# Selective-scan loops of a two-layer decoder: part of the product of the states with C moves to GpSimd, and the product with B waits for less

## The chip, the core and the metric

The kernel runs on one core of a Trainium2 chip. The metric is the time of one execution of the whole program on the device, in microseconds (us), as the median of several runs. In the text PE is TensorE, DVE is VectorE, ACT is ScalarE, POOL is GpSimd and SP is SyncE, whose queue here issues the loads.

## What is computed

The reference is a decoder of two layers over `x` (8 batches x 256 positions x 256 features): a selective scan, a recurrent cross block and a quantized gated MLP in the first layer, then self attention, cross attention and a mixture of experts. The change touches the selective scan of the first layer alone, which runs beside the recurrence of the cross block:

```python
# selective scan; delta, xp: 512 channels; A: 512 x 16 states; B_t, C_t: 16 states
def step(h, inp):
    x_t, dt_t, B_t, C_t = inp
    A_bar = 1.0 + A[None] * dt_t[..., None]
    B_bar = B_t[:, None, :] * dt_t[..., None]
    h = A_bar * h + B_bar * x_t[..., None]
    y_t = jnp.sum(C_t[:, None, :] * h, axis=-1)
...
# recurrence of the cross block ("the chain"), one step for each position
inp = retained @ Wi.T + bi
gate = sigmoid(inp @ Wg.T + bg)
blended = gate * state + (1.0 - gate) * inp
state = tanh(blended @ A.T + inp @ Bm.T)
```

## The kernel before

**Chunks and loops.** The 256 positions are cut into four chunks of 64. In chunk s the scan loop has 64 steps, one for each pair of a state n (16) and a block of 128 channels (4). A step works on all 8 batches x 64 positions at once, as tiles of 128 partitions x 512 elements. In chunks 1 to 3 each scan step also carries one step of the chain for the chunk before it; chunk 0 has scan steps alone, and behind chunk 3 a fifth loop has chain steps alone. The loops are written as 8 steps a trip (`u`), 8 trips (`i`), with `j = 8 * i + u`. Between two loops lies a stretch of products, norms and softplus (some 60 us) that prepares the next chunk.

**One scan step.**
- ACT (L692, L697, L721) writes the decays `abar` into two PSUM banks, halves of 4 batches each, copies the carried state into column 0 of `dbx`, and saves the last state.
- POOL (L1709, the "drive") writes `dbx[:, u % 2] = um * B`, 128x512, from SBUF to SBUF.
- DVE runs two scans (L1177, `tensor_tensor_scan`, 4 batches each) with the decays from PSUM and `dbx` from SBUF into `hh[:, u % 2]`, and then the product `hc[:, u % 2] = hh * C` (L1185, 128x512, both inputs in SBUF).
- PE adds `hc` into the bank `ybank[u % 4]` by a product with the identity (L1823), in 32-bit, two instructions.

**One chain step** (chunks 1 to 3). DVE makes `gsf` and `gs2[:, 0]` (L1160, L1161, 128x16) from the last tanh and after them, one product L1185 later, `gs2[:, 1]` (L1154, `second_half`). PE multiplies `gs2[:, 0]` with three parts of the matrix (L1798), runs one wide filler product (L1807), multiplies `gs2[:, 1]` (L1798), adds the stateless part of the next step (L1791) and comes then to L1823. ACT takes the tanh (L707, L709).

**DVE's order** in a step of chunks 1 to 3 is written by hand: L1154, scan, scan, L1160, L1161, L1185, and L1154 of the next step. All of L1154, L1160, L1161 and L1185 have two inputs in SBUF; a scan has one in PSUM.

**What sets when a drive starts.** Drive j waits until scan j-2 is done (`scans`; `dbx` has two buffers). It waits besides, in chunks 1 to 3, for the L1154 that stands just ahead of the scans of step j-1 (`gs_ready`), and in chunk 0 for the product L1185 of step j-2 (`hc_ready`), after which the scans of step j-1 begin. For the first step of each group of four it waits for the rows of B and C (`bc_loaded`), which SP loads (L566) into one of two halves of `bc`, once the products L1185 that read that half are done. The semaphores `scans`, `hc_ready` and `hc_used` begin at 2, 5 and 2, so that the waits of the first steps fall through.

Of the kernel before, what the change touches and what calls it, by code (L numbers as in the profile page):

```python
# [21 lines left out]
NS = 16  # L22
# [12 lines left out]
ROOT = float(0x5F3759DF)  # L35
TINY = 1e-5
SOFT = 2.5
GSC = 1024.0


# [107 lines left out]
def build_program(nc, dr):  # L148
    ctx = ExitStack()
    with ctx:  # L150
# [6 lines left out]
        def sem(name):  # L157
            return ctx.enter_context(nc.semaphore(name))
# [175 lines left out]
        scan_seen = sem("scan_seen")  # L334
        h_saved = sem("h_saved")
        hc_ready = sem("hc_ready")
        h_in = sem("h_in")
        hc_used = sem("hc_used")
        gs_first = sem("gs_first")
# [104 lines left out]
        def btc(ap):  # L444

            return ap.rearrange("p (b t) -> p b t", b=B)
# [78 lines left out]
        def _(sp):  # L525
# [21 lines left out]
            for s in range(NCH + 1):  # L547
                if s < NCH:

                    if s + 1 < NCH:  # L550
                        if s:
                            sp.wait_ge(zs_ready, s)
                            sp.wait_ge(x1_ready, s)
                        sp.dma_start(xTc[:, (s + 1) % 2], dr["xT"][:, s + 1]).then_inc(in_xT[(s + 1) % 2], 16)
                        sp.dma_start(xtk[:, (s + 1) % 2], dr["x_tok"][s + 1]).then_inc(in_xtk[(s + 1) % 2], 16)

                    sp.wait_ge(xd_ready, s + 1)
                    sp.dma_start(dr["bcd"][s], xd[DTR:96, :]).then_inc(bc_stored, 16)
                    sp.wait_ge(bc_stored, 16 * (s + 1))
                    src = dr["bcd"][s].rearrange("(a n) t -> n a t", a=2)  # L560

                    def load_rows(i):
                        for u in range(2):

                            sp.wait_ge(hc_ready, 4 * (NS * s + 2 * i + u) + 1)
                            sp.dma_start(bc[:, u], src[bass.ds(2 * i + u, 1)].broadcast_to([P, 2, CC]))\  # L566
                              .then_inc(bc_loaded[u], 16)

                    load_rows(0)
                if s >= 2:  # L570
                    move_x2(s - 2)
                if s < NCH:
                    with sp.Fori(1, NS // 2) as i:
                        load_rows(i)
# [441 lines left out]
        def _(dve):  # L1016
            own = Own(dve, dve_own)
            dve.sem_inc(scans, 2)
            dve.sem_inc(hc_ready, 5)
            dve.sem_inc(gs_ready, 1)  # L1020

            def link(ins):
# [127 lines left out]
            for s in range(NCH + 1):  # L1150
# [12 lines left out]
                def scan_steps(i, last):  # L1163
                    for u in range(8):
# [5 lines left out]
                        dve.wait_ge(drive_done, jj + 1)  # L1170
                        dve.wait_ge(h_in, jj + 1)
                        dve.wait_ge(h_saved, jj + 1)
                        for h, done in enumerate((half_scans, scans)):
                            q = slice(4 * h, 4 * h + 4)
                            if h:
                                dve.wait_ge(abar_ready, 2 * jj + 2)
                            dve.tensor_tensor_scan(hh[:, u % 2, q].rearrange("p b t -> p (b t)"),  # L1177
                                                   abar[h][:, :, :].rearrange("p b t -> p (b t)"),
                                                   dbx[:, u % 2, q].rearrange("p b t -> p (b t)"), 0.0,
                                                   ALU.mult, ALU.add).then_inc(done, 1)  # L1180
                        if s and not (last and u == 7):
                            chain_input(j + 1, u + 1)
                        dve.wait_ge(scans, jj + 3)
                        dve.wait_ge(hc_used, jj + 1)
                        dve.tensor_tensor(btc(hc[:, u % 2, :]), hh[:, u % 2, :, 1:], btc(bc[:, u // 4, 1, :]),  # L1185
                                          ALU.mult).then_inc(hc_ready, 1)

                def chain_steps(i, last):
# [503 lines left out]
        def _(pool):  # L1692
# [3 lines left out]
            pool.iota(x_row[:, :, D:D + 1].bitcast(I32), [[P, 16], [1, 1]], base=0, channel_multiplier=1)  # L1696
            pool.iota(empty[:, D:D + 1].bitcast(I32), [[1, 1]], base=2 * T, channel_multiplier=1).then_inc(counted, 1)
            for s in range(NCH):
                def drives(i):
                    for u in range(8):  # L1700
                        j = 8 * i + u
                        if u % 4 == 0:
                            pool.wait_ge(bc_loaded[u // 4], 16 * ((NS // 2) * s + i + 1))
                        pool.wait_ge(scans, 64 * s + j + 1)
                        if s:
                            pool.wait_ge(gs_ready, 64 * (s - 1) + j + 1)
                        else:
                            pool.wait_ge(hc_ready, j + 4)
                        pool.tensor_tensor(dbx[:, u % 2, :, 1:], btc(um[:, u % 4, :]), btc(bc[:, u // 4, 0, :]),  # L1709
                                           ALU.mult).then_inc(drive_done, 1)  # L1710

                pool.wait_ge(dt_ready, s + 1)
                with pool.Fori(0, NS // 2) as i:
                    drives(i)

            pool.wait_ge(front_done, 1)
            pool.wait_ge(emptied, 16)
# [16 lines left out]
        def _(pe):  # L1734
# [47 lines left out]
            for s in range(NCH + 1):  # L1782
# [34 lines left out]
                def scan_steps(i, last):  # L1817
                    for u in range(8):
                        j = 8 * i + u
                        if s and not (last and u == 7):  # L1820
                            chain_step(j + 1, u + 1, not (last and u == 6))
                        pe.wait_ge(hc_ready, 64 * s + j + 6)
                        pe.matmul(ybank[u % 4][:, :], ident[:, :], hc[:, u % 2, :], start=False, stop=True,  # L1823
                                  skip_group_check=True).then_inc(hc_used, 1)

# [510 lines left out]
```

## Time and profile before

| what | value |
|---|---|
| median of 3 runs | 2123.62 us (2121.47 to 2129.29) |
| the profiled execution | 2127.94 us, of which the span of the trace 2126.1 |
| PE busy | 1785.8 us (84% of the span) |
| DVE busy | 1556.4 us (73%) |
| ACT busy | 956.1 us (45%) |
| POOL busy | 363.2 us (17%), of which drives L1709 324.9 us |
| scans L1177 | 512, 327.1 us |
| products with C, L1185 | 256, 174.8 us |
| products into ybank, L1823 | 512 instructions, 306.1 us |

The span counts from the first instruction of the trace to the last. A row of the timeline gives the start in us, the duration in us, the engine, the line of the kernel, the operation, output <- inputs with their shapes, and the count of instructions that are merged; behind it in brackets the idle time of the engine before it and who ended that. A duration on DVE and POOL reaches to the last write, so that the next instruction of the engine begins a little before it ends; the distance from start to start is what one instruction costs its engine. A row of busy times gives the stretch, its length, and for PE, PEld (loads of weights), DVE, ACT and POOL the busy us with the count of instructions, then the granted clock of TensorE as a share of 2.4 GHz, the share of the DMA engines and GB/s.

### The profile page before, as it was taken

To read this page: it belongs to the slowest core of one execution; us is meant where nothing else is said; L and a number is where in the kernel's file an instruction comes from. 1 tells how busy PE (TensorE), PEld (TensorE's weight loads), DVE (VectorE), ACT (ScalarE), POOL (GpSimd) and SP (SyncE) were. 2 spreads that over 40 slices of the span, in tenths; PEclk is the share of its full clock that TensorE was granted. 3 is DMA by queue.
4 is the path that set the end of the run, shared out by engine and by line. 5 is a ranking of instruction groups with operands and counts; after the bars stand their busy time and mean duration, and the time that the engine had idled before them with its cause. 6 is when DMAs were issued, how large, how long until landed. Compare 5 with 4: busy or idle time off the path is not lost.

```text
span 2126.1 us, 43681 instructions
## 1 busy us (share of the span) xinstructions
PE 1785.8 (84%) x12838; PEld 1083.5 (51%) x12838; DVE 1556.4 (73%) x4779; ACT 956.1 (45%) x3219; POOL 363.2 (17%) x302
## 2 busy tenths in 40 slices
PE   6667999999989986846558878988999999985995
PEld 2113454455545543623335555555666666654884
DVE  5997999699779964468856777774566666652776
ACT  3553566366536632225535544543455544531221
POOL 1660455055315520000000000000000000020111
PEclk9889999999999996568859988789999999997998
DMA  4221121122112201038000000000000000013320
GB/s 188 65 67 41 33 64 42 46 55 59 30 32 62 64 13 70 0 129 179 0 0 1 1 0 0 0 1 6 6 6 6 5 6 5 1 35 124 108 79 9
DMA packets 46539, 87.31 MB, mean 41 GB/s; under 512 B 8206, under 2 KB 24463, under 8 KB 43728
## 3 DMA queue, kind: packets, MB, share of 16 engines
q1 hardware_dynamic: 44592, 81.73, 13.4%
q0 software_dynamic: 1824, 4.21, 0.6%
q8 instruction: 45, 0.74, 0.1%
q14 instruction: 78, 0.64, 0.1%
HBM read 70.15 MB, written 14.46 MB: 40 GB/s over the span
## 4 chain that ended last, share of the span: by engine, by line
PE 62%; DVE 21%; issue 8%; ACT 6%; DMA 1%; DVEq 1%; SPq 1%; ACTq 0%; POOL 0%; POOLq 0%
PE gbank L1738 26%; PE ybank L1823 9%; PE cbank L1798 8%; PE ybank L1738 4%; DVE scan_out L1177 3%; PE cbank L2106 3%; ACT gbank L692 2%; PE cbank L2014 2%; PE ybank L2095 2%; PE cbank L1807 2%; PE cbank L1791 2%; PE gbank L2030 1%; DVE a_e L1420 1%; PE ybank L2002 1%; DVE hs L1368 1%
## 5 line engine op out<-in xcount | busy, mean ns | idle before, releaser
L1709 POOL TENSOR_TENSOR dbx<-um,bc 128x512 f32<-128x512 f32 x256 | 324.9, 1269 | 437.2 <-DVEq L1093 202.2
L1823 PE MATMUL ybank<-scan_out,ident 128*128 128x512 f32 x512 | 306.1, 683 | 40.9 <-DVE scan_out L1185 40.2
L1177 DVE TENSOR_TENSOR_SCAN scan_out<-gbank,dbx 128x260 f32<-128x260 f32 x512 | 327.1, 678 | 3.2 <-POOL dbx L1709 1.3
L692 ACT ACTIVATE gbank<-ee,a_coef 128x256 f32<-128x256 f32 x512 | 244.4, 477 | 71.0 <-DVE scan_out L1177 52.2
L1798 PEld LDWEIGHTS cbank<-gs,a_part 128*128 128x128 bf16 x5120 | 162.9, 98 | 220.9 <-DVE gs L1161 159.5
L1798 PE MATMUL cbank<-gs,a_part 128*128 128x8 f16 x5120 | 200.5, 168 | 29.2 <-DVE gs L1161 26.9
L1721 POOL DMA_INDIRECT moved<-x_row,r_desti x16 | 15.9, 996 | 1151.6 <-issue 1125.0
L1185 DVE TENSOR_TENSOR scan_out<-scan_out,bc 128x512 f32<-128x512 f32 x256 | 174.8, 683 | 2.3
L707 ACT ACTIVATE s_cur<-cbank 128x16 f32<-128x16 f32 x256 | 46.9, 183 | 212.5 <-PE cbank L1798 212.5
L1823 PEld LDWEIGHTS ybank<-scan_out,ident 128*128 128x128 f32 x512 | 79.6, 196 | 111.2 <-DVE scan_out L1185 107.8
L843 ACT ACTIVATE x_e<-ybank,x_nm 128x256 f32<-128x256 f32 x256 | 117.5, 479 | 18.8 <-DVE x_nm L1406 12.2
L2014 PE MATMUL cbank<-ident,a_e 128*128 128x128 f32 x384 | 71.1, 333 | 46.8 <-DVE a_e L1420 46.5
L1160 DVE TENSOR_TENSOR gsf<-work,s_cur 128x16 f32<-128x16 f32 x256 | 59.6, 233 | 65.1 <-ACT s_cur L707 52.3
L843 ACT ACTIVATE a_e<-ybank,a_nm 128x128 f32<-128x128 f32 (+1 forms) x256 | 103.8, 423 | 7.3 <-DVE a_nm L1406 5.1
L1406 DVE TENSOR_REDUCE x_nm<-ybank 128x2 f32<-128x512 f32 x128 | 82.0, 683 | 18.2 <-PE ybank L2095 18.2
L1406 DVE TENSOR_REDUCE a_nm<-ybank 128x1 f32<-128x128 f32 (+1 forms) x256 | 73.3, 349 | 21.4 <-PE ybank L2005 21.4
L1791 PE MATMUL cbank<-pparts,identb 128*128 (+1 forms) x768 | 80.2, 180 | 9.7 <-DVEq L1281 8.8
L2014 PEld LDWEIGHTS cbank<-ident,a_e 128*128 128x128 f32 x384 | 53.2, 168 | 61.6 <-issue 44.7
L1738 PE MATMUL ybank<-m_xT,w 128*128 128x256 f32 x352 | 80.1, 386 | 0.7 <-ACT m_xT L992 0.7
L1791 PEld LDWEIGHTS cbank<-pparts,identb 128*128 128x128 bf16 x768 | 62.0, 102 | 35.4 <-issue 19.1
L2106 PE MATMUL cbank<-ident,x_e 128*128 128x128 f32 x512 | 68.9, 278 | 11.9 <-DVE x_e L1420 11.9
L1738 PE MATMUL gbank<-w_o,m_hT 128*128 128x256 f32 x352 | 77.9, 380 | 0.9 <-ACT m_hT L999 0.9
(291 smaller groups left out, 3466.8 us busy)
## 6 DMA issues: line engine op xcount, KB each, us to landing
bc<-bcd SPq DMA_DIRECT2D x64, 512.0 KB, 4.8
w<-in_w SPq DMA_DIRECT2D x11, 1024.0 KB, 5.0
moved<-empty SPq DMA_DIRECT2D x1, 8995.0 KB, 45.8
m_xs<-moved SPq DMA_DIRECT2D x11, 257.0 KB, 2.9
xTc<-in_xT SPq DMA_DIRECT2D x4, 512.0 KB, 4.6
ctxT<-in_ctxT SPq DMA_DIRECT2D x1, 2048.0 KB, 13.7
xtk<-in_x_tok SPq DMA_DIRECT2D x4, 512.0 KB, 9.8
x_row<-x2c SPq DMA_DIRECT2D x32, 64.0 KB, 2.1
```

What stands on the lines that cost most here:

```text
L692: act.activation(abar[h][:, :, 1:], btc(ee[:, u % 4, :])[:, 4 * h:4 * h + 4, :], ACT.Identity, scale=a_coef[:, bass.ds(j, 1)], bias=1.0).t ...
L843: ins = act.activation(w["e"][:, n % 4, lo:hi], banks[n % 4][:, lo:hi], ACT.Exp, bias=w["nm"][:, n, h:h + 1], accum_out=w["sm"][:, n, h:h ...
L1177: dve.tensor_tensor_scan(hh[:, u % 2, q].rearrange("p b t -> p (b t)"), abar[h][:, :, :].rearrange("p b t -> p (b t)"), dbx[:, u % 2, q].r ...
L1185: dve.tensor_tensor(btc(hc[:, u % 2, :]), hh[:, u % 2, :, 1:], btc(bc[:, u // 4, 1, :]), ALU.mult).then_inc(hc_ready, 1)
L1406: ins = dve.tensor_reduce(out, scores, AX.X, ALU.max, negate=True)
L1709: pool.tensor_tensor(dbx[:, u % 2, :, 1:], btc(um[:, u % 4, :]), btc(bc[:, u // 4, 0, :]), ALU.mult).then_inc(drive_done, 1)
L1738: ins = pe.matmul(out, lhs, rhs, start=start and q == 0, stop=stop and q == n - 1, skip_group_check=skip)
L1791: pe.matmul(cbank[u % 2][:, 0:16], identb[:, :], pparts[:, bass.ds(j, 1), q, :].rearrange("p o c -> p (o c)"), start=q == 0, stop=False, s ...
L1798: ins = pe.matmul(cbank[u % 2][:, m * B:(m + 1) * B], a_parts[a][:, k, m * P:(m + 1) * P], gs2[:, g, k * B:(k + 1) * B], start=False, stop ...
L1823: pe.matmul(ybank[u % 4][:, :], ident[:, :], hc[:, u % 2, :], start=False, stop=True, skip_group_check=True).then_inc(hc_used, 1)
L2014: ins = pe.transpose(banks[4 + n % 2][:, c], w["e"][:, n % 4, c], ident[:, :])
L2106: ins = pe.transpose(banks[4 + n % 2][:, kt * S + h * P:kt * S + (h + 1) * P], w["e"][:, n % 4, h * S + kt * P:h * S + (kt + 1) * P], iden ...
```

## The change

POOL takes the last two of the eight batches (`BV = 6` stay on DVE) of the product with C, as an instruction of its own (`rest`, 128x128) with a semaphore of its own, `hc_rest`. DVE's L1185 keeps six batches (128x384). POOL's order becomes: drive 0, and then for each step j drive j+1 and rest j. The drive keeps its waits for `bc_loaded` and for scan j-2; those for `gs_ready` and `hc_ready` are gone. The rest waits for its own scan j and for a free `hc` buffer. Those that waited for `hc_ready` alone wait for `hc_rest` too: PE ahead of L1823, SP ahead of the loads of `bc`, and DVE, which must not scan into `hh` before the rest of two steps earlier has read it.

```diff
--- before.py
+++ after.py
@@ -35,6 +35,7 @@
 ROOT = float(0x5F3759DF)
 TINY = 1e-5
 SOFT = 2.5
+BV = 6
 GSC = 1024.0
 
 
@@ -334,6 +335,7 @@
         scan_seen = sem("scan_seen")
         h_saved = sem("h_saved")
         hc_ready = sem("hc_ready")
+        hc_rest = sem("hc_rest")
         h_in = sem("h_in")
         hc_used = sem("hc_used")
         gs_first = sem("gs_first")
@@ -563,6 +565,7 @@
                         for u in range(2):
 
                             sp.wait_ge(hc_ready, 4 * (NS * s + 2 * i + u) + 1)
+                            sp.wait_ge(hc_rest, 4 * (NS * s + 2 * i + u) + 1)
                             sp.dma_start(bc[:, u], src[bass.ds(2 * i + u, 1)].broadcast_to([P, 2, CC]))\
                               .then_inc(bc_loaded[u], 16)
 
@@ -1017,6 +1020,7 @@
             own = Own(dve, dve_own)
             dve.sem_inc(scans, 2)
             dve.sem_inc(hc_ready, 5)
+            dve.sem_inc(hc_rest, 5)
             dve.sem_inc(gs_ready, 1)
 
             def link(ins):
@@ -1170,6 +1174,7 @@
                         dve.wait_ge(drive_done, jj + 1)
                         dve.wait_ge(h_in, jj + 1)
                         dve.wait_ge(h_saved, jj + 1)
+                        dve.wait_ge(hc_rest, jj + 4)
                         for h, done in enumerate((half_scans, scans)):
                             q = slice(4 * h, 4 * h + 4)
                             if h:
@@ -1182,7 +1187,7 @@
                             chain_input(j + 1, u + 1)
                         dve.wait_ge(scans, jj + 3)
                         dve.wait_ge(hc_used, jj + 1)
-                        dve.tensor_tensor(btc(hc[:, u % 2, :]), hh[:, u % 2, :, 1:], btc(bc[:, u // 4, 1, :]),
+                        dve.tensor_tensor(btc(hc[:, u % 2, :])[:, 0:BV], hh[:, u % 2, 0:BV, 1:], btc(bc[:, u // 4, 1, :])[:, 0:BV],
                                           ALU.mult).then_inc(hc_ready, 1)
 
                 def chain_steps(i, last):
@@ -1696,22 +1701,31 @@
             pool.iota(x_row[:, :, D:D + 1].bitcast(I32), [[P, 16], [1, 1]], base=0, channel_multiplier=1)
             pool.iota(empty[:, D:D + 1].bitcast(I32), [[1, 1]], base=2 * T, channel_multiplier=1).then_inc(counted, 1)
             for s in range(NCH):
-                def drives(i):
+                def drive(i, u, j):
+                    if u % 4 == 0:
+                        pool.wait_ge(bc_loaded[u // 4], 16 * ((NS // 2) * s + i + 1))
+                    pool.wait_ge(scans, 64 * s + j + 1)
+                    pool.tensor_tensor(dbx[:, u % 2, :, 1:], btc(um[:, u % 4, :]), btc(bc[:, u // 4, 0, :]),
+                                       ALU.mult).then_inc(drive_done, 1)
+
+                def rest(i, u, j):
+                    pool.wait_ge(scans, 64 * s + j + 3)
+                    pool.wait_ge(hc_used, 64 * s + j + 1)
+                    pool.tensor_tensor(btc(hc[:, u % 2, :])[:, BV:], hh[:, u % 2, BV:, 1:], btc(bc[:, u // 4, 1, :])[:, BV:],
+                                       ALU.mult).then_inc(hc_rest, 1)
+
+                def works(i, last):
                     for u in range(8):
                         j = 8 * i + u
-                        if u % 4 == 0:
-                            pool.wait_ge(bc_loaded[u // 4], 16 * ((NS // 2) * s + i + 1))
-                        pool.wait_ge(scans, 64 * s + j + 1)
-                        if s:
-                            pool.wait_ge(gs_ready, 64 * (s - 1) + j + 1)
-                        else:
-                            pool.wait_ge(hc_ready, j + 4)
-                        pool.tensor_tensor(dbx[:, u % 2, :, 1:], btc(um[:, u % 4, :]), btc(bc[:, u // 4, 0, :]),
-                                           ALU.mult).then_inc(drive_done, 1)
+                        if not (last and u == 7):
+                            drive(i + (u + 1) // 8, (u + 1) % 8, j + 1)
+                        rest(i, u, j)
 
                 pool.wait_ge(dt_ready, s + 1)
-                with pool.Fori(0, NS // 2) as i:
-                    drives(i)
+                drive(0, 0, 0)
+                with pool.Fori(0, NS // 2 - 1) as i:
+                    works(i, False)
+                works(NS // 2 - 1, True)
 
             pool.wait_ge(front_done, 1)
             pool.wait_ge(emptied, 16)
@@ -1820,6 +1834,7 @@
                         if s and not (last and u == 7):
                             chain_step(j + 1, u + 1, not (last and u == 6))
                         pe.wait_ge(hc_ready, 64 * s + j + 6)
+                        pe.wait_ge(hc_rest, 64 * s + j + 6)
                         pe.matmul(ybank[u % 4][:, :], ident[:, :], hc[:, u % 2, :], start=False, stop=True,
                                   skip_group_check=True).then_inc(hc_used, 1)
```

## Rows read from the trace of the kernel before

**Rows 1.** Busy time by engine in the scan loops of chunks 0 and 1.

```profile
42.00:166.00 124.00, 85.38 (x129) 20.91 (x127) 121.09 (x192) 72.08 (x253) 79.57 (x63) 0.88 0.22 59
228.50:366.00 137.50, 135.48 (x1639) 70.25 (x1636) 136.51 (x380) 90.04 (x381) 79.54 (x63) 0.98 0.19 54
```

**Rows 2.** Timeline, VectorE and GpSimd, one step of chunk 1's loop.

```profile
351.99 1.27 DVE L1177 TENSOR_TENSOR_SCAN scan_out<-gbank,dbx 128x260 f32<-128x260 f32 x2
352.15 1.27 POOL L1709 TENSOR_TENSOR dbx<-um,bc 128x512 f32<-128x512 f32 x1 [0.88 <-DVE gs L1154]
353.19 0.26 DVE L1160 TENSOR_TENSOR gsf<-work,s_cur 128x16 f32<-128x16 f32 x1
353.37 0.16 DVE L1161 TENSOR_TENSOR gs<-work,s_cur 128x16 f16<-128x16 f32 x1
353.46 0.68 DVE L1185 TENSOR_TENSOR scan_out<-scan_out,bc 128x512 f32<-128x512 f32 x1
354.06 0.16 DVE L1154 TENSOR_TENSOR gs<-gsf,gs 128x16 f16<-128x16 f32 x1
354.15 1.27 DVE L1177 TENSOR_TENSOR_SCAN scan_out<-gbank,dbx 128x260 f32<-128x260 f32 x2
```

**Rows 3.** Timeline, TensorE alone, one step of the same loop.

```profile
355.74 0.46 PE L1798 MATMUL cbank<-gs,a_part 128*128 128x8 f16 x12
356.06 0.37 PE L1807 MATMUL cbank<-a_part,identb 128*128 128x496 bf16 x1
356.43 0.35 PE L1798 MATMUL cbank<-gs,a_part 128*128 128x8 f16 x8
356.64 0.22 PE L1791 MATMUL cbank<-pparts,identb 128*128 128x16 bf16 x3
356.72 1.10 PE L1823 MATMUL ybank<-scan_out,ident 128*128 128x512 f32 x2
```

**Rows 4.** Timeline, VectorE, steps of chunk 0's loop.

```profile
101.67 0.69 DVE L1185 TENSOR_TENSOR scan_out<-scan_out,bc 128x512 f32<-128x512 f32 x1
103.60 0.69 DVE L1185 TENSOR_TENSOR scan_out<-scan_out,bc 128x512 f32<-128x512 f32 x1
104.39 1.29 DVE L1177 TENSOR_TENSOR_SCAN scan_out<-gbank,dbx 128x260 f32<-128x260 f32 x2
```

**Rows 5.** Timeline between loops 1 and 2; last row: all of L1061.

```profile
417.50 1.12 DVE L1268 TENSOR_SCALAR work<-work 128x512 f32<-128x512 f32 x2
418.17 1.58 POOL L1709 TENSOR_TENSOR dbx<-um,bc 128x512 f32<-128x512 f32 x1 [53.99 <-DVEq L1093]
418.53 1.25 DVE L1061 TENSOR_TENSOR l<-lr 128x4 f32<-128x4 f32 x1
...
L1061 DVE TENSOR_TENSOR l<-lr x8: 150/162/1247, 194.6 to 921.4; 128x4 f32<-128x4 f32 x8
```

**Rows 6.** Groups of instructions: L1160 in chunk 1's loop, then in chain-only loop.

```profile
L1160 DVE TENSOR_TENSOR gsf<-work,s_cur 128x16 f32<-128x16 f32 x63 | 15.9, 253 | 1.0 <-ACT s_cur L707 1.0
...
L1160 DVE TENSOR_TENSOR gsf<-work,s_cur 128x16 f32<-128x16 f32 x64 | 11.2, 175 | 59.8 <-ACT s_cur L707 49.0 <-DMA w<-in_w_down 10.8
```

**Rows 7.** Timeline, VectorE, the first steps of chunk 1's loop.

```profile
228.49 1.29 DVE L1177 TENSOR_TENSOR_SCAN scan_out<-gbank,dbx 128x260 f32<-128x260 f32 x2 [0.38 <-ACT dbx L697]
229.69 0.15 DVE L1160 TENSOR_TENSOR gsf<-work,s_cur 128x16 f32<-128x16 f32 x1
229.84 0.69 DVE L1185 TENSOR_TENSOR scan_out<-scan_out,bc 128x512 f32<-128x512 f32 x1
234.52 0.17 DVE L1160 TENSOR_TENSOR gsf<-work,s_cur 128x16 f32<-128x16 f32 x1 [0.57 <-ACT s_cur L707]
```

**Rows 8.** Timeline, GpSimd: its small instructions and chunk 0's first drives.

```profile
0.84 0.14 POOL L1694 IOTA count<- 128x16 int32 x1 [0.39 <-POOLq L2331]
40.63 2.48 POOL L1709 TENSOR_TENSOR dbx<-um,bc 128x512 f32<-128x512 f32 x2 [39.16 <-DVEq L1093]
```

**Rows 9.** Tile bc: transfers from issue to landing.

```profile
DMA to landing us min/median/max: 4.5/4.8/6.2
```

## The prediction

> **What bounds the kernel now.** I read the busy times of the four scan loops first, since the change touches nothing else. In the loop of chunk 1 DVE is busy for 136.5 of 137.5 us and PE for 135.5; in that of chunk 0 DVE is busy for 121.1 of 124.0 us, PE for 85.4 [rows 1]. So DVE sets the pace in all four, and in chunks 1 to 3 PE stands right behind it. The timeline of one step shows DVE without a gap: from scans at 351.99 to scans at 354.15, a period of 2.15 us [rows 2]. From start to start the two scans take 1.20, L1160 0.18, L1161 0.09, L1185 0.60, L1154 0.09.
>
> PE's own step, added up from start to start, is 0.32 (first part of the chain) + 0.37 (filler) + 0.21 (second part) + 0.08 (stateless part) + 1.10 (the two L1823) = 2.08 us [rows 3]. That is the floor for chunks 1 to 3: at most 0.07 us of each step can be won, whatever DVE saves. In chunk 0 the period is 1.93 (L1185 at 101.67 and 103.60), with 0.19 more once in eight steps, where DVE's loop turns over (the scans at 104.39 stand 0.79 behind L1185 [rows 4], elsewhere it costs 0.60): 1.95 on average.
>
> **The point that decides: DVE and POOL exclude each other.** Between two loops one drive runs beside other work of DVE. L1061, a product of 128x4 elements, then takes 1.25 us, where its median is 0.16; it ends at 419.78, the drive at 419.75. The drive itself, which began under a tensor_scalar that ended at 418.62, took 1.58 us instead of 1.27 [rows 5]. So each held up the other: the drive got going about 418.48 (0.13 before the tensor_scalar's end), and L1061 about 419.62 (0.13 before the drive's end). I read this as a lock that an instruction holds from its start to 0.13 us before its end, and for which a waiting instruction of the other engine comes in before the next one of the same. The loops show the edge of it: L1160, 0.175 us without POOL, takes 0.253 beside it [rows 6], because the drive that started at 352.15 holds on to about 353.29 and L1160 at 353.19 has to wait for that [rows 2]. The scans are not held up: they have one input in PSUM, and run at full pace under every drive. The wait that the change removes is thus what keeps each drive beside the scans.
>
> The Trainium skill says the same (SBUF — State Buffer, Who interferes with whom): a VectorE instruction with two SBUF inputs contends with a GpSimd one that reads SBUF, and the one that comes second fully blocks; by this rule, the trace agrees. It speaks against the change: all that POOL gets here must be kept clear of L1154, L1160, L1161 and L1185.
>
> **What the change adds and removes, chunks 1 to 3.** Count from the start of L1160, t.
> - L1185 shrinks. 512 elements cost 0.60 from start to start and 16 cost 0.09 [rows 2], 1.03 ns each, so 128 fewer save 0.13: duration 0.55, lock 0.42.
> - The rest on POOL. No row shows it. In proportion to the drive it would take 1.27 / 4 = 0.32 us. With a fixed part like the iota's 0.14 [rows 8] it is 0.14 + 1.13 / 4 = 0.42. I take 0.40, near the upper end, since POOL's instructions have shown such a fixed part in every small one. It holds the lock for 0.27 (bounds 0.19 to 0.29).
> - Its place. L1185 starts at t + 0.15, 0.06 after the scans' end (229.69 and 229.84 [rows 7], scans to 229.78). POOL starts 0.08 after what releases it (L1154 ends at 352.07, drive at 352.15; one wait), and here it has one more wait to pass. So I expect L1185 to be first by some 0.05 us. It lets go at t + 0.57, and the rest, waiting, goes in front of L1154, which was due at t + 0.62. The rest lets go at t + 0.84; then L1154 0.09 and the scans 1.20: the next L1160 at **t + 2.13**.
> - The next drive starts 0.03 before the rest's end (two drives in a row are 2.48 long instead of 2.54 [rows 8]), at t + 0.94, just as the scans do, and holds until t + 2.08: L1160 is no longer held up.
> So 0.13 saved on L1185 and 0.11 on L1160 and what follows it, 0.22 paid at L1154: 2.13 against 2.15, 192 steps x -0.02 = **-4 us**. With 0.32 for the rest DVE would be at 2.05 and PE's 2.08 decides: -13. With 0.42 it is 2.15, and if POOL needs 0.10 more between rest and drive for its waits, the drive's lock ends at t + 2.20: up to +10.
>
> By the Trainium skill's page GPSIMD Engine Reference (Elementwise, side-by-side cycle accounting) a two-input elementwise instruction costs about 2.6 cycles of 1.2 GHz for an element; as an estimate from that page the rest would be 1.27 - 384 x 2.17 ns = 0.44 us, and the line above would read +4 us instead of -4. No row here shows it.
>
> **Chunk 0.** DVE alone would come to 1.93 - 0.13 = 1.80. But from the start of L1185 the lock is held for 0.42, by the rest to 0.42 + 0.27, and by the drive, which starts at 0.79, to 0.79 + 1.14 = 1.93; the next L1185, ready at 1.78, waits for that. So 1.93 (bounds 1.85 and 1.95) against 1.95: **-1 us** (-6 to 0).
>
> **Edges.**
> - The steps in which the tanh comes late. L1160 then starts up to 0.57 after the scans (234.52 [rows 7]); there are two such steps at the start of each of three loops, of which one stands in the rows. Now POOL has waited for L1154 each time. In the new order rest and drive run at once, and L1160 or L1185 meets a drive that holds on for 1.6 us behind the scans' end: 1.0 later. 6 x 1.0 = **+6**.
> - Drive 1 now follows drive 0 at once between the loops, where drive 0 already costs DVE 1.09 (L1061 [rows 5]); DVE has no gap there, and each further drive holds it once more: 3 x 1.1 = **+3**. Bounds 0 and 3.
> - Loop ends: the last L1823 waits for the rest behind L1185, 4 x 0.3 = **+1**.
> - More waits: PE's for hc_rest stands ahead of L1823 in its queue, with the next chain step queued behind it; the rest is done at t + 0.97, and PE comes to L1823 about t + 1.3, so nothing. DVE's for the rest of two steps earlier, with the scans queued behind it, is long met. SP's likewise, with later loads behind it: a load issued at about t + 0.8 lands 4.5 to 6.2 us later [rows 9] by t + 7.0, and its drive is now due at t + 3 x 2.13 + 0.94 = 7.3, earlier than before but later than that. If a load did come late, the drive has still 1 us until its scan.
>
> Sum: -4 - 1 + 6 + 3 + 1 = **+5 us** on the profiled 2127.94. That execution lies 4.3 above the median of the runs; on the median 2123.62 it makes 2129, and I say **2130**. Own range: -13 - 6 + 7 = -12 to +10 + 0 + 10 = +20, that is 2112 to 2144.
>
> **Rivals.**
> - *The rest gets in front of L1185* (slower). The margin is 0.05 us, worked out from one latency. The point: POOL's request earlier than 0.06 us after the scans' end. It has that also when a drive ends behind the scans by more than 0.1, since the rest then follows at its heels. Then L1185 comes second, and the drive, waiting behind the rest, goes in front of L1154 and holds it and the scans for 1.14. The period: 0.18 + 0.27 (rest) + 0.42 (L1185) + 1.14 (drive) + 0.09 + 1.20 = 3.30. In every step that is 1.15 x 192 = +221, 2345 us. Against it in every step: behind such a step POOL is idle and the next goes the good way; in every second step it is +110, some **2235**. For it: POOL is free and waiting at each scan's end. PE would then idle over 1 us in a step, and its granted clock, 0.98 of 2.4 GHz in the loop of chunk 1, was 0.88 in that of chunk 0 [rows 1], where PE pauses. Chance 0.25.
> - *The lock costs nothing here* (faster). If L1154 slips in before the rest, or the small products are let through, only DVE's saving is left: chunks 1 to 3 at PE's 2.08, 192 x -0.07 = -13, chunk 0 at 1.80, 64 x -0.13 = -8: **2102**. Against it: L1061 with four elements was held for all of a drive. For it: all I know of the order at the lock comes from three meetings. Chance 0.2.
> - *POOL was what DVE waited for*, so that releasing the drive is worth something by itself: no scan in the loops starts behind a gap [rows 2], and each drive ends 0.7 us or more ahead of its scans (353.42 and 354.15). Nothing; no case of its own.
>
> **How the numbers follow.** Forecast 0.52, slower rival 0.25, faster rival 0.2, other 0.03. About 0.5% (11 us) is what a measurement of this kernel can tell from none. Faster by more: 0.2 and 0.08 of the forecast's low end, 0.28. Slower by more: 0.25, 0.12 of the forecast (above 2134) and 0.02, 0.39. Same: 0.33. Range: from 2100, a little under the faster rival, to 2240, with the rival in every second step; beyond lie the rival in every step and what is unforeseen.
>
> **What would show it.** Right: L1185 about 0.55 long and starting 0.15 behind L1160; L1154 or the scans behind it with 0.2 us more; rests of 0.5 to 0.8 us in the profile, since their wait for the lock counts as duration; drives starting with the scans; L1160 back at 0.16 to 0.18; a period near 2.13. Wrong: L1185 or L1154 over 1 us long beside a drive, and a period near 3.3 in all or some steps (slower rival); no DVE instruction lengthened and PE without a gap at 2.08 (faster rival). What would make the forecast wrong most easily is POOL's latency, in that one race, and the length of the rest.

## The result, and the profile after

The changed kernel takes 2144.02 us (median of 4 runs, 2138.12 to 2150.51), the kernel before 2125.7 us (median of 4): a ratio of 1.0089, with a 95% interval of 1.0062 to 1.0116. It is slower by about 18 us; forecast were 2130 us, with 2100 to 2240 as the range. The profiled execution has a span of 2142.1 us against 2126.1, 16.0 more.

The page of the changed kernel, its head and the groups that answer to those of before (the drive is L1708 now, the rest L1714, the product on DVE L1190, the scans L1182, the chain's products L1158, L1164 and L1165):

```profile
span 2142.1 us, 44359 instructions
...
PE 1774.8 (83%) x12807; PEld 1097.5 (51%) x12838; DVE 1568.6 (73%) x4779; ACT 956.2 (45%) x3219; POOL 554.6 (26%) x558
...
L1708 POOL TENSOR_TENSOR dbx<-um,bc 128x512 f32<-128x512 f32 x256 | 325.2, 1271 | 194.6 <-DVEq L1097 194.6
...
L1182 DVE TENSOR_TENSOR_SCAN scan_out<-gbank,dbx 128x260 f32<-128x260 f32 x512 | 326.6, 676 | 3.9 <-ACT dbx L700 1.4
...
L1714 POOL TENSOR_TENSOR scan_out<-scan_out,bc 128x128 f32<-128x128 f32 x256 | 201.5, 787 | 70.4 <-DVE scan_out L1182 56.8
L1190 DVE TENSOR_TENSOR scan_out<-scan_out,bc 128x384 f32<-128x384 f32 x256 | 149.6, 584 | 2.3
```

DVE's product fell from 174.8 to 149.6 us, and POOL took on 201.5 us of rests (the products of the last two batches), 0.787 each. A rest that waits for nothing takes 0.43 (below): nearly half of the 0.787 is waiting for DVE.

The 16.0 us can be placed by the starts of the first and the last scans of each loop, as the timelines of the two kernels have them:

```
                    before              after         before  after   more
loop of chunk 0   41.92 to 164.43    41.71 to 164.22  122.51  122.51   0.0
  to chunk 1                                           64.06   66.24  +2.2
loop of chunk 1  228.49 to 364.91   230.46 to 370.10  136.42  139.64  +3.2
  to chunk 2                                           63.09   64.47  +1.4
loop of chunk 2  428.00 to 564.77   434.57 to 575.22  136.77  140.65  +3.9
  to chunk 3                                           63.09   64.48  +1.4
loop of chunk 3  627.86 to 764.27   639.70 to 780.39  136.41  140.69  +4.3
before the first and behind the last scan                            -0.3
```

**The steady step** is as long as before: 2.14 us in chunks 1 to 3 (2.15 before) and 1.93 in chunk 0. The timeline of the changed kernel, chunk 1, DVE and POOL:

```profile
349.89 0.14 DVE L1164 TENSOR_TENSOR gsf<-work,s_cur 128x16 f32<-128x16 f32 x1
350.04 0.54 DVE L1190 TENSOR_TENSOR scan_out<-scan_out,bc 128x384 f32<-128x384 f32 x1
350.04 0.83 POOL L1714 TENSOR_TENSOR scan_out<-scan_out,bc 128x128 f32<-128x128 f32 x1
...
350.51 0.40 DVE L1158 TENSOR_TENSOR gs<-gsf,gs 128x16 f16<-128x16 f32 x1
350.83 1.27 DVE L1182 TENSOR_TENSOR_SCAN scan_out<-gbank,dbx 128x260 f32<-128x260 f32 x2
350.84 1.26 POOL L1708 TENSOR_TENSOR dbx<-um,bc 128x512 f32<-128x512 f32 x1
...
352.03 0.14 DVE L1164 TENSOR_TENSOR gsf<-work,s_cur 128x16 f32<-128x16 f32 x1
```

L1190 starts 0.15 behind L1164; the rest starts at the same time and is 0.83 long; L1158 is 0.40 long instead of 0.16, and its last 0.16 comes after the rest's reads; scans and drive start together, and the next L1164 is not held up (0.14; it was 0.26 in [rows 2]). What DVE saves on L1190 and L1164 it pays at L1158.

**The long steps.** In the loops of chunks 1 to 3 there are 3, 4 and 4 steps of 3.28 to 3.61 us, all among the first nine. Before, there were two a loop, of 2.6 to 2.9 us. Chunk 1 again, two such steps in a row:

```profile
236.11 0.43 POOL L1714 TENSOR_TENSOR scan_out<-scan_out,bc 128x128 f32<-128x128 f32 x1
236.50 1.26 POOL L1708 TENSOR_TENSOR dbx<-um,bc 128x512 f32<-128x512 f32 x1
236.71 1.08 DVE L1164 TENSOR_TENSOR gsf<-work,s_cur 128x16 f32<-128x16 f32 x1 [0.68 <-ACT s_cur L710]
...
238.36 1.27 DVE L1182 TENSOR_TENSOR_SCAN scan_out<-gbank,dbx 128x260 f32<-128x260 f32 x2
...
239.63 0.17 DVE L1164 TENSOR_TENSOR gsf<-work,s_cur 128x16 f32<-128x16 f32 x1
239.71 0.48 POOL L1714 TENSOR_TENSOR scan_out<-scan_out,bc 128x128 f32<-128x128 f32 x1 [1.95 <-DVE scan_out L1182]
239.72 0.17 DVE L1165 TENSOR_TENSOR gs<-work,s_cur 128x16 f16<-128x16 f32 x1
239.81 0.80 DVE L1190 TENSOR_TENSOR scan_out<-scan_out,bc 128x384 f32<-128x384 f32 x1
240.15 1.57 POOL L1708 TENSOR_TENSOR dbx<-um,bc 128x512 f32<-128x512 f32 x1
240.53 1.23 DVE L1158 TENSOR_TENSOR gs<-gsf,gs 128x16 f16<-128x16 f32 x1
241.68 1.27 DVE L1182 TENSOR_TENSOR_SCAN scan_out<-gbank,dbx 128x260 f32<-128x260 f32 x2
```

At 236.11 the tanh is late. POOL goes on at once with rest and drive, and L1164, which could start at 236.71, waits to the end of the drive: 1.08 us for 16 elements. In the next step the tanh is there in time again, but the rest (239.71) is just ahead of L1190 (239.81). L1190 becomes 0.80 long, the drive queues behind it (1.57), and L1158 behind the drive: 1.23 us. The steps are 3.60 and 3.32 long. Over the steady period the long steps cost 4.1, 5.3 and 5.2 us, those of before 1.1, 1.4 and 1.0: a difference of 11.1, and the three loops are 11.4 longer.

**Between the loops** both drives run at once now. The timeline of the changed kernel ahead of chunk 2's loop:

```profile
422.89 2.85 POOL L1708 TENSOR_TENSOR dbx<-um,bc 128x512 f32<-128x512 f32 x2 [50.62 <-DVEq L1097]
422.90 3.30 DVE L1273 TENSOR_SCALAR work<-work 128x512 f32<-128x512 f32 x2
...
426.12 0.15 DVE L1065 TENSOR_TENSOR l<-lr 128x4 f32<-128x4 f32 x1
...
L1273 DVE TENSOR_SCALAR work<-work x8: 597/1674/1710, 220.9 to 821.0; 128x512 f32<-128x512 f32 x8
```

From the start of the two tensor_scalars to the end of L1065 it is 3.37 us where it was 2.28 (L1268 and L1061 in [rows 5]): 1.1 for the second drive, as much as the first had cost. The stretch to chunk 1 is 2.2 longer, and that can't be put down to the second drive alone: in the kernel with the split and the old hold, below, drive 1 starts just ahead of the scans as before, and this stretch is 65.8 us long all the same.

The last row, all eight L1273 of the kernel (shortest, median and longest in ns), shows something that the division into one and two inputs in SBUF leaves out. L1273 has one tensor input, in SBUF, and takes 0.60 us when it is left alone, but 1.7 in six of eight cases, behind a drive each time in the three stretches before chunks 1 to 3. So an instruction with one input in SBUF can be held up too.

### The profile page after: what moved, and what is told of

The parts are those of the page before. It is cut to its first block, busy times and chain, and to the rows that moved or that the text cites. A ratio compares the mean times of both kernels' runs of the same rounds, so it can differ in the third digit from the quotient of the medians.

```text
span 2142.1 us, 44359 instructions
## 1 busy us (share of the span) xinstructions
PE 1774.8 (83%) x12807; PEld 1097.5 (51%) x12838; DVE 1568.6 (73%) x4779; ACT 956.2 (45%) x3219; POOL 554.6 (26%) x558
## 4 chain that ended last, share of the span: by engine, by line
PE 45%; DVE 17%; issue 6%; ACT 3%; DMA 1%; DVEq 1%; SPq 0%; POOL 0%; ACTq 0%; POOLq 0%
PE gbank L1752 23%; PE ybank L1752 4%; PE cbank L1812 3%; PE ybank L1838 3%; PE cbank L2121 3%; PE ybank L2110 2%; PE cbank L2029 2%; DVE a_e L1425 1%; PE gbank L2045 1%; PE ybank L2017 1%; DVE a_nm L1411 1%; DVE hs L1373 1%; DVE a_pt L1435 1%; DVE gsf L1164 1%; DVE scan_out L1182 1%
## 5 line engine op out<-in xcount | busy, mean ns | idle before, releaser
L1708 POOL TENSOR_TENSOR dbx<-um,bc 128x512 f32<-128x512 f32 x256 | 325.2, 1271 | 194.6 <-DVEq L1097 194.6
L1838 PE MATMUL ybank<-scan_out,ident 128*128 128x512 f32 x512 | 306.2, 683 | 51.0 <-POOL scan_out L1714 43.0
L1182 DVE TENSOR_TENSOR_SCAN scan_out<-gbank,dbx 128x260 f32<-128x260 f32 x512 | 326.6, 676 | 3.9 <-ACT dbx L700 1.4
L1812 PEld LDWEIGHTS cbank<-gs,a_part 128*128 128x128 bf16 x5120 | 175.9, 99 | 203.5 <-DVE gs L1165 130.5
L1714 POOL TENSOR_TENSOR scan_out<-scan_out,bc 128x128 f32<-128x128 f32 x256 | 201.5, 787 | 70.4 <-DVE scan_out L1182 56.8
L1190 DVE TENSOR_TENSOR scan_out<-scan_out,bc 128x384 f32<-128x384 f32 x256 | 149.6, 584 | 2.3
L1838 PEld LDWEIGHTS ybank<-scan_out,ident 128*128 128x128 f32 x512 | 81.7, 201 | 125.0 <-DVE scan_out L1190 107.8
L1158 DVE TENSOR_TENSOR gs<-gsf,gs 128x16 f16<-128x16 f32 x256 | 90.1, 352 | 3.3 <-DVE gbank L1209 1.0
L1164 DVE TENSOR_TENSOR gsf<-work,s_cur 128x16 f32<-128x16 f32 x256 | 43.8, 171 | 63.2 <-ACT s_cur L710 51.6
```

Source lines behind the costliest of these rows:

```text
L1190: dve.tensor_tensor(btc(hc[:, u % 2, :])[:, 0:BV], hh[:, u % 2, 0:BV, 1:], btc(bc[:, u // 4, 1, :])[:, 0:BV], ALU.mult).then_inc(hc_ready, 1)
L1714: pool.tensor_tensor(btc(hc[:, u % 2, :])[:, BV:], hh[:, u % 2, BV:, 1:], btc(bc[:, u // 4, 1, :])[:, BV:], ALU.mult).then_inc(hc_rest, 1)
L1812: ins = pe.matmul(cbank[u % 2][:, m * B:(m + 1) * B], a_parts[a][:, k, m * P:(m + 1) * P], gs2[:, g, k * B:(k + 1) * B], start=False, stop ...
```

## The experiments

The ratios are to runs of the kernel before that were taken together with each experiment (medians 2128.81 us, and 2125.93 for the last two).

My theory was: DVE's instructions with two inputs in SBUF and POOL's exclude each other; in the steady step that makes the change worth nothing; the loss lies in the starts of the loops and between them, where nothing holds the drive any more. The rivals: it is the split itself that costs; hold-ups are short; TensorE is what bounds.

### The hold of the drive put back, the split kept

```diff
                 def drive(i, u, j):
...
                     pool.wait_ge(scans, 64 * s + j + 1)
+                    if s and u == 1:
+                        pool.wait_ge(gs_first, 64 * (s - 1) + j)
+                    pool.wait_ge(hc_ready, 64 * s + j + 4)
                     pool.tensor_tensor(dbx[:, u % 2, :, 1:], ...
```

Expected: 

> The split stays as in the changed kernel; only the hold of the drive is put back in another form: drive j waits until DVE has done its six batches of the product of step j-2 (and drive 1 until the chain's first small product of its loop). My theory (the steady step of the changed kernel is as long as before, 2.14 us, since rest and drive fit around DVE's products; its loss is the long steps of 3.3 to 3.6 us at the start of each loop and drive 1 between the loops, both because nothing holds the drive): long steps fall from 3.3-3.6 us to 2.6-2.9 as before the change, the steady period stays at 2.14 us and 1.93 us, and the time is 8 to 16 us below the changed kernel, 2128 to 2136 us, ratio to before 0.998 to 1.005. Rival (the split itself costs, the hold is of no account): no change against the changed kernel, ratio 1.009.

Measured: 2136.62 us, ratio 1.0035 (1.0018 to 1.0053) to the kernel before, where the changed kernel stands at 1.0089. The steady steps stay at 2.14 and 1.93; there is no step of over 3 us any more, the longest are 2.92; the loops of chunks 1 to 3 take 137.9, 137.8 and 136.9 us instead of 139.6, 140.7 and 140.7. So 8.4 us of the loss in the loops hang on the missing hold, as the theory has it, and not on the split. The gain, 7.4 us between the medians, is just under the 8 to 16 that I expected: there are still three late steps a loop in two of the loops, and the stretches between loops did not get shorter together (66.1, 66.3 and 63.7 us). A part of that is in the trace. Drive 1 is held only until the chain's first small product, and so it now runs at the head of the loop, where L1158 queues behind it:

```profile
433.18 1.27 POOL L1711 TENSOR_TENSOR dbx<-um,bc 128x512 f32<-128x512 f32 x1 [8.34 <-DVE gs L1165]
433.54 0.94 DVE L1158 TENSOR_TENSOR gs<-gsf,gs 128x16 f16<-128x16 f32 x1 [0.31 <-DVE gbank L1209]
```

This costs some 0.75 us in each of the three loops. Why the second stretch is 66.3 long I have not followed up.

### The drive released, nothing split

```diff
                         pool.wait_ge(scans, 64 * s + j + 1)
-                        if s:
-                            pool.wait_ge(gs_ready, 64 * (s - 1) + j + 1)
-                        else:
-                            pool.wait_ge(hc_ready, j + 4)
                         pool.tensor_tensor(dbx[:, u % 2, :, 1:], ...
```

Expected: 

> The other half of the change alone: the drive is released (no wait for the chain or the product), the product with C stays whole on DVE. Lock theory: the drive asks 0.08 us behind the scans' end, just behind the start of L1185, comes in ahead of L1154 and holds it for 1.14 us: steps of 3.2 us in chunks 1 to 3, some 192 x 1.05 = +200 us, ratio 1.09 or more; chunk 0 unchanged at 1.93 us. Rival (hold-ups are short, or DVE's small products are let through): period 2.08 to 2.2 us, ratio within 1 per cent.

Measured: 2309.16 us, ratio 1.0836 (1.0801 to 1.087), a little under the 1.09 that I expected. Every step of chunks 1 to 3 is 3.10 to 3.12 us, but for the last of each, which has no drive and takes 2.04; chunk 0 stays at 1.93. The timeline of this kernel, DVE and POOL:

```profile
352.58 0.68 DVE L1185 TENSOR_TENSOR scan_out<-scan_out,bc 128x512 f32<-128x512 f32 x1
352.58 1.80 POOL L1705 TENSOR_TENSOR dbx<-um,bc 128x512 f32<-128x512 f32 x1 [1.31 <-DVE scan_out L1177]
...
353.18 1.24 DVE L1154 TENSOR_TENSOR gs<-gsf,gs 128x16 f16<-128x16 f32 x1
354.34 1.27 DVE L1177 TENSOR_TENSOR_SCAN scan_out<-gbank,dbx 128x260 f32<-128x260 f32 x2
```

The drive asks at the moment at which L1185 starts, waits for it (1.80 instead of 1.27), and goes ahead of L1154, which takes 1.24 us for 16 elements. This is the lock in its plainest form, and the slower rival's mechanism as the rule in every step. The granted clock fell with it, from 0.899 to 0.831 of 2.4 GHz over the span: in the loop of chunk 1 it is 0.71, where it was 0.98, and PE is busy there for 168.6 of 197.5 us. PE does not set the pace for that: DVE is busy, waits for the lock included, for 196.5 of the 197.5 us. Released alone, the drive costs 180 us, 174 of them in the three loops. In the changed kernel it costs nearly nothing in the steady steps because the rest stands in front of it in POOL's queue: the rest blocks L1158 for a quarter of a microsecond, and meanwhile the drive cannot get in ahead of it.

### Split, with the old hold

```diff
                     pool.wait_ge(scans, 64 * s + j + 1)
+                    if s:
+                        pool.wait_ge(gs_ready, 64 * (s - 1) + j + 1)
+                    else:
+                        pool.wait_ge(hc_ready, j + 4)
                     pool.tensor_tensor(dbx[:, u % 2, :, 1:], ...
```

Expected: 

> The first half of the change alone: two batches on GpSimd, the drive held by its old waits. Theory: the drive starts 0.16 us behind the scans again and ends behind them, so the rest follows at its heels and gets in ahead of L1190 instead of behind it; no drive waits behind it. Steady step in chunks 1 to 3 is 0.02 to 0.15 us longer than 2.15, that is 2.17 to 2.30 us, no long steps of over 3 us; time 2130 to 2155 us. Rival (the split saves DVE's 0.13 us whenever the drive stays where it was): period 2.08 us, time 2105 us.

Measured: 2154.24 us (two runs), ratio 1.0108 (1.0067 to 1.0149), inside the expected 2130 to 2155. The steady step is 2.26, in the last eight steps 2.33; the longest are 2.92. The timeline:

```profile
350.83 1.27 POOL L1712 TENSOR_TENSOR dbx<-um,bc 128x512 f32<-128x512 f32 x1 [0.58 <-DVE gs L1158]
...
351.87 0.26 DVE L1164 TENSOR_TENSOR gsf<-work,s_cur 128x16 f32<-128x16 f32 x1
352.05 0.16 DVE L1165 TENSOR_TENSOR gs<-work,s_cur 128x16 f16<-128x16 f32 x1
352.06 0.46 POOL L1718 TENSOR_TENSOR scan_out<-scan_out,bc 128x128 f32<-128x128 f32 x1
352.14 0.79 DVE L1190 TENSOR_TENSOR scan_out<-scan_out,bc 128x384 f32<-128x384 f32 x1
...
352.85 0.16 DVE L1158 TENSOR_TENSOR gs<-gsf,gs 128x16 f16<-128x16 f32 x1
```

The drive starts 0.16 behind the scans as before the change and so ends late: L1164 is held up again (0.26), and the rest, ready at the drive's end (352.06), is ahead of L1190 (352.14), which becomes 0.79 long. The split saves nothing by itself, and in the loops the two halves of the change need each other: a steady step is 2.26 or 3.11 with one of them and 2.14 with both. The three loops together are 12.7 us longer here than in the changed kernel. The whole times of these two can't be told apart (1.0108 and 1.0089, with intervals that overlap): the stretch behind the last scan, which the edit does not touch, was 4.2 us shorter in this profile, and over all the kernels here it varies from 1355.9 to 1367.2 us.

### The hold moved, nothing split

```diff
                         pool.wait_ge(scans, 64 * s + j + 1)
-                        if s:
-                            pool.wait_ge(gs_ready, 64 * (s - 1) + j + 1)
-                        else:
-                            pool.wait_ge(hc_ready, j + 4)
+                        if s and u == 1:
+                            pool.wait_ge(gs_first, 64 * (s - 1) + j)
+                        pool.wait_ge(hc_ready, 64 * s + j + 4)
                         pool.tensor_tensor(dbx[:, u % 2, :, 1:], ...
```

Expected: 

> No split at all; only the wait of the drive moves, in chunks 1 to 3, from L1154 of step j-1 to the product L1185 of step j-2, which stands just ahead of it (drive 1 waits for the chain's first small product). The drive then starts some 0.08 us earlier, with the scans. Theory: L1160 is no longer held up at the end of the drive (0.16 to 0.18 us instead of 0.25), DVE's step falls to 2.04 to 2.07 us and TensorE's own 2.08 us becomes the bound: 192 x -0.07 = -13 us, ratio 0.992 to 0.996. Rival (the drive still ends too late, or gets ahead of L1154): period 2.15 us or above 3 us, ratio 1.00 or over 1.05.

Measured: 2112.88 us, ratio 0.9911 (0.9885 to 0.9937): faster than the kernel before and than the changed one. The timeline:

```profile
352.04 1.28 DVE L1177 TENSOR_TENSOR_SCAN scan_out<-gbank,dbx 128x260 f32<-128x260 f32 x2
352.12 1.27 POOL L1708 TENSOR_TENSOR dbx<-um,bc 128x512 f32<-128x512 f32 x1 [0.80 <-DVE scan_out L1185]
...
353.24 0.18 DVE L1160 TENSOR_TENSOR gsf<-work,s_cur 128x16 f32<-128x16 f32 x1
353.34 0.16 DVE L1161 TENSOR_TENSOR gs<-work,s_cur 128x16 f16<-128x16 f32 x1
353.43 0.68 DVE L1185 TENSOR_TENSOR scan_out<-scan_out,bc 128x512 f32<-128x512 f32 x1
```

Drive to scans is 0.08 now, where it was 0.16; the drive's last reads are done when L1160 wants to start (0.18 long instead of 0.26), and the period is 2.07. The three loops are 14.4 us shorter together. So some 0.08 us of each of 192 steps had been lost to a drive that started 0.08 too late, and moving one wait gets them back without any work being moved. The ratio is just below the expected 0.992 to 0.996; what I gave as the bound behind it was wrong, as the next run shows.

### Six batches on DVE and the other two left out

The kernel of the run before, with two batches of the product done by nobody, and `scan_out` set to zero once at the start.

```diff
             dve.memset(hstate[:, :, :], 0.0).then_inc(setup_dve, 1)
+            dve.memset(scan_out[:, :], 0.0)
...
-                        dve.tensor_tensor(btc(hc[:, u % 2, :]), hh[:, u % 2, :, 1:], btc(bc[:, u // 4, 1, :]),
+                        dve.tensor_tensor(btc(hc[:, u % 2, :])[:, 0:6], hh[:, u % 2, 0:6, 1:], btc(bc[:, u // 4, 1, :])[:, 0:6],
```

Expected: 

> This kernel leaves work out: DVE multiplies six of the eight batches with C and nobody does the other two; the drive waits for the product L1185 as in the run before. It measures what the saving on DVE is worth when GpSimd does nothing for it. Theory: TensorE's own step is the floor (2.06 to 2.08 us), so in chunks 1 to 3 the period stays at 2.06 us though DVE needs 1.91; chunk 0 falls from 1.93 to 1.80 us, 64 x -0.13 = -8 us: time 2102 to 2106 us, some 8 us below the kernel with the moved wait alone. Rival (DVE is still the bound in chunks 1 to 3): period 1.93 us and time near 2080 us.

Measured: 2089.41 us, ratio 0.9835 (0.9817 to 0.9853). Chunk 0 is at 1.79 as expected, but chunks 1 to 3 are at 1.93 and not at 2.06. The rival was right: DVE is still the bound there, and TensorE's floor of 2.08 us does not exist. (The rival's time was 2080; of the 9 us between, 7 lie behind the last scan, 1366.4 us here against 1359.5 in the run before.) The timeline, with PE:

```profile
305.71 1.12 PE L1823 MATMUL ybank<-scan_out,ident 128*128 128x512 f32 x2
...
306.48 0.54 DVE L1186 TENSOR_TENSOR scan_out<-scan_out,bc 128x384 f32<-128x384 f32 x1
...
306.67 0.45 PE L1798 MATMUL cbank<-gs,a_part 128*128 128x8 f16 x12
306.97 0.37 PE L1807 MATMUL cbank<-a_part,identb 128*128 128x496 bf16 x1
...
307.18 0.34 PE L1798 MATMUL cbank<-gs,a_part 128*128 128x8 f16 x8
307.38 0.32 PE L1791 MATMUL cbank<-pparts,identb 128*128 x3
307.64 1.12 PE L1823 MATMUL ybank<-scan_out,ident 128*128 128x512 f32 x2
...
308.40 0.55 DVE L1186 TENSOR_TENSOR scan_out<-scan_out,bc 128x384 f32<-128x384 f32 x1
```

L1186 starts every 1.92 us. L1823 starts at 305.71 with a duration of 1.12, and the next product of PE starts 0.96 behind it; the filler costs 0.21 where it cost 0.37 in [rows 3]. A step of PE takes 1.93 us (305.71 to 307.64). So the duration, whose end is modelled in the profile, is longer than what the two products cost PE. In [rows 3] no next L1798 stands behind L1823, and I had taken its duration of 1.10 for its cost; the filler's 0.37 had PE's wait for L1154 in it.

### Seven batches on DVE

`BV = 7` in the changed kernel.

Expected: 

> The changed kernel with seven batches on DVE and one on GpSimd. Theory (the rest stands in front of L1158 for its lock, and the product in front of the rest): the rest is 0.29 us long where it was 0.43 (the drive's 1.27 less 448 x 2.19 ns), L1190 0.07 us longer, so the steady step is 2.14 - 0.14 + 0.07 = 2.07 us, near TensorE's floor; chunk 0 at 1.86 to 1.88; long steps at the loops' start as in the changed kernel; time 2143 - 13 - 4, that is 2122 to 2132 us, ratio 0.998 to 1.002. Rival (GpSimd's cost is a fixed one, whatever its size): steady step 2.20 us and time 2150 us or more.

Measured: 2132.21 us, ratio 1.0027 (1.0014 to 1.004), just outside the expected 2122 to 2132, and 12 us below the changed kernel. The timeline:

```profile
351.66 0.14 DVE L1164 TENSOR_TENSOR gsf<-work,s_cur 128x16 f32<-128x16 f32 x1
...
351.81 0.61 DVE L1190 TENSOR_TENSOR scan_out<-scan_out,bc 128x448 f32<-128x448 f32 x1
351.81 0.79 POOL L1714 TENSOR_TENSOR scan_out<-scan_out,bc 128x64 f32<-128x64 f32 x1
...
352.35 0.29 DVE L1158 TENSOR_TENSOR gs<-gsf,gs 128x16 f16<-128x16 f32 x1
352.56 1.27 DVE L1182 TENSOR_TENSOR_SCAN scan_out<-gbank,dbx 128x260 f32<-128x260 f32 x2
352.57 1.26 POOL L1708 TENSOR_TENSOR dbx<-um,bc 128x512 f32<-128x512 f32 x1
```

The steady step is 2.09 to 2.10 (2.07 expected), that of chunk 0 1.89. L1190 is 0.61 long and L1158 0.28. So the cost of the rest does go by its size: with half the batches L1158 loses 0.12 instead of 0.24 to it. The saving on DVE is 0.07 for each batch (0.68, 0.61, 0.54), the price at L1158 0.12: in chunks 1 to 3 each batch that moves costs more than it saves. The 12 us are not the steady step alone: there are 1, 2 and 4 steps of over 3 us in the three loops instead of 3, 4 and 4, which is 5 us of them.

## Why the prediction was right, point by point

**The lock** stood in a few rows of the trace of before, and every run confirms it: VectorE products of 16 elements of 0.9 to 1.25 us where they come second behind a drive (L1164, L1158, L1154), and scans that run at 1.27 beside other drives. No run here separated which property of an instruction matters. The second input in SBUF is not the whole of it, since L1273 with one is held up as well; that the scans, with one input in PSUM, go free is the evidence on the other side.

**The steady step.** 2.13 forecast, 2.14 measured; in chunk 0 1.93 and 1.93, with L1190 at 0.70 instead of 0.56 in most steps, held by the drive as forecast. The terms fit as well: L1190 0.55 (0.54 to 0.55), the rest 0.40 (0.43 at 236.11, where it waits for nothing), L1158 with some 0.22 more (0.24), drive and scans together (350.84 and 350.83), L1160's 0.08 won back. The forecast of -4 and -1 us came out as 0 and 0: what the steady steps win (0.01) goes at the turns of the loop, where a step is 2.20 to 2.25 long.

**The race for the lock** I had put at 0.05 us in favour of L1190. By the profile's starts it is 0.00 (both at 350.04). It goes the right way in every steady step, and the wrong way in five steps in which DVE reaches L1190 a few hundredths late (0.10 against it at 239.81, where L1164 stands 0.07 later behind the scans than in a steady step; 0.04 or less in two others). The margin that I had worked out was not there, so that it went the right way in all steady steps was luck in part.

**The edges** were the term of the sum that was mis-sized: "6 x 1.0 = +6" for the late steps; measured +11.1 in all. There are 11 long steps and not 6, of two kinds. In six of them (3.60 to 3.61) the tanh is late, as in the six long steps of before; they cost 8.8 us over the steady period where those of before cost 3.5, so +5.3 for the +6 of the forecast. In the other five (3.28 to 3.33) the tanh is in time and the rest is ahead of L1190: the slower rival's mechanism, at 1.2 us each, together +5.8.

The step that failed is the sum's silence on these five: it let a late step cost its own delay once and gave the rival's mechanism nothing outside the rival's own case. In each loop one of the five stands right behind the first late step; the other two stand by themselves. Each such step holds up L1158 and with it the chain. That a later tanh is late for this reason is how I read the order of the steps; no run shows it by itself. With the hold put back the loops are 8.4 us shorter.

For drive 1 between the loops 3.3 were forecast and 1.1 for each is what the stretch ahead of chunk 2 shows; the three stretches together are 5.0 longer. Part of what remains is the last L1838 of each loop, which waits for the rest now: 372.41 is 1.00 behind L1190's start (371.41), where it was 0.75 before (366.21 to 366.96).

**Sum.** +5 forecast, +16 in the profiled spans: 5 of gain in the steady steps that did not come, 5 more in the long steps (the five with the rest ahead), and 1 more between and at the ends of the loops make up the difference. The time lies at the upper end of the forecast's own range (2112 to 2144) and so is slower by more than the 0.5% that can be told, to which I had given 0.39, the largest of the three chances, though the forecast of 2130 itself lies within those 11 us. That 2144 lies within 2100 to 2240 says little for the working: the upper part of that range was there for the slower rival in every second step, and its mechanism came in a few steps of each loop only.

**The rivals.** The slower rival is real, but its place is the start of each loop. The faster one was mispriced, by the floor of TensorE that does not exist: if the kernel with two batches left out is taken for one without a lock, the changed kernel would have run at 1.93 us a step in chunks 1 to 3 and not at 2.08, by estimate some 2089 us and not 2102. It did not come about, so the error stayed without consequence. The price of the removed wait by itself, 180 us, shows how much hung on the order in POOL's queue.

## What to carry to other kernels

Before work is moved from DVE to POOL, list which instructions of either read SBUF, those with two inputs there first, and find one place in the trace where they overlap; a tiny product that takes as long as POOL's instruction is the sign. If they exclude each other, POOL's work is free only beside DVE's other work (here the scans), and it is the start of POOL's instruction that wants tuning: 0.08 us there was worth 0.9%, while moving a quarter of a product gained nothing in the steady step and cost 0.9% in all. A wait that seems to hold an engine back without need may be what keeps its order, and the steps at the start of a loop, where a late operand or a delay of some hundredths of a microsecond lets the other engine in first, have to be priced apart from the steady ones.

## What the runs showed of the hardware that I had not expected

A duration of PE is no cost: L1823 is 1.10 to 1.12 long in every kernel, yet with DVE faster PE came to its next products 0.96 behind its start, and a step that had added up to 2.08 ran at 1.93. A floor for PE has to be taken from a stretch where PE waits for nothing, and the kernel before shows none in the loops of chunks 1 to 3.

POOL's two-input multiply is 1.27 us for 512 elements and 0.43 for 128: 2.2 ns for an element with 0.15 fixed, close to the iota's 0.14 ([rows 8]). For 64 elements that would make 0.29, and the shortest rest of the kernel with seven batches is 0.32 (at 232.13), so the line is a little off at the small end.
